# Attention with a routed expert layer: half-size places moved to the front of the expert stage, and normalizations spread over more quads

### What is the reference?

```python
x = x + _layernorm(attention(_layernorm(x), Wq, bq, Wk, bk, Wv, bv))
# second block, on xin = _layernorm(x):
xn = layernorm(xin) * ln_gamma + ln_beta
abel_out = gelu(xn @ abel_w + abel_b)
topw, topi = top_k(xn @ moe_gate_w + moe_gate_b, 2)      # softmax of topw
h = gelu(xn @ ew1[e] + eb1[e])                           # 256 -> 512, expert e
eo = h @ ew2[e] + eb2[e]                                 # 512 -> 256
moe_out = (weighted sum of eo over the 2 experts) @ expm(gens[0]) @ expm(gens[1]) @ expm(gens[2])
gate = sigmoid(concat(abel_out, moe_out) @ gc_w + gc_b)
x = x + _layernorm(xin + abel_out * (1 - gate) + moe_out * gate)
```

### Which lines change?

The table's columns are laid out anew: place 0 is the one that holds a pair or an odd half, places 1 to 7 are the singles, and 8 to 70 the other pairs. The loops of the expert stage unroll their first 12 places instead of the first 4, since size is known there at build time. Separately, ScalarE's four normalizations of the context move from quad 5 (one for each of its four exponentials) to quads 4 and 5 (one for every second exponential), those of x from quad 6 to quads 6 and 7, and those of the context in the step after the last batch's projection from quad 3 to quads 3 and 4.

```diff
-LAST_NORM_CTX, LAST_STATS_AT, LAST_Z_AT = 3, 6, 10
+LAST_NORM_CTX, LAST_STATS_AT, LAST_Z_AT = (3, 4), 6, 10
-NORM_CTX, NORM_X = 5, 6
+NORM_CTX, NORM_X = (4, 5), (6, 7)
...
-    wide = np.concatenate([np.arange(NE), np.arange(NE) * region, np.arange(pairs), pairs + k // 2,
-                           np.zeros(pairs), k % 2 * P, spare]).astype(np.float32)
+    wide = np.concatenate([np.arange(NE), np.arange(NE) * region, [pairs - 1], pairs + k // 2, np.arange(pairs - 1),
+                           [0], k % 2 * P, np.zeros(pairs - 1), spare]).astype(np.float32)
...
+        self.ODDS_AT = 0
...
-                        if q == (LAST_NORM_CTX if s == B else NORM_CTX) and finish:
-                            norm_ctx(s - 2, n)
-                        if q == NORM_X and (not isinstance(s, int) or s + 1 < B):
-                            norm_x(s + 1, 1 - par, n)
+                        at = LAST_NORM_CTX if s == B else NORM_CTX
+                        if q in at and finish and n % 2:
+                            norm_ctx(s - 2, 2 * at.index(q) + n // 2)
+                        if q in NORM_X and s + 1 < B and n % 2:
+                            norm_x(s + 1, 1 - par, 2 * NORM_X.index(q) + n // 2)
...
-            no, before_last, behind = kept.pair_no, NE - 1, slice(z.PAIRS - 1, z.RTILES)
+            no, before_last, behind = kept.pair_no, NE - 1, slice(z.ODDS_AT, z.ODDS_AT + NE)
...
-            for t in range(4):
-                step(t, t, 0)
-            with eng.Fori(1, B - 1) as i:
+            for t in range(12):
+                step(t, t % 4, t // 4)
+            with eng.Fori(3, B - 1) as i:
...
-            return 1 if isinstance(t, int) and t >= z.PAIRS else RB
+            return 1 if isinstance(t, int) and z.ODDS_AT < t <= z.ODDS_AT + z.SINGLES else RB
...
-            return RB * z.PAIRS + t - z.PAIRS if isinstance(t, int) and t > z.PAIRS else RB * t
+            if isinstance(t, int):
+                return RB * t - min(max(t - z.ODDS_AT - 1, 0), z.SINGLES)
+            return RB * t - z.SINGLES
```

### What did one profiled run look like?

How to read it: one execution, slowest core, us unless ns; L and a number is a source line. 1 busy time by engine, 2 the same in 40 slices (tenths; PEclk the granted TensorE clock), 3 DMA queues, 4 the chain that set the end, 5 groups by cost and what they waited for, 6 DMA issues and landing times. The chain is left out here.

```text
span 1722.4 us, 33082 instructions
## 1 busy us (share of the span) xinstructions
PE 1500.2 (87%) x10271; PEld 1033.1 (60%) x10272; DVE 1219.9 (71%) x3678; ACT 891.6 (52%) x1775; POOL 686.2 (40%) x698
## 2 busy tenths in 40 slices
PE   7999999999989999998999898799999999999300
PEld 5755455555545555554555466688888888888200
DVE  5667788888788788878977855456556555566197
ACT  3146766776676677667667664233333333332144
POOL 1011233533443343344244415144444444445277
PEclk9999999999999999999999999899999999999755
DMA  8132244345435434543543347655656565655397
GB/s 219 58 123 69 86 156 148 120 141 173 128 106 179 156 114 137 173 131 111 173 155 111 114 148 240 188 100 117 141 103 149 105 151 103 153 105 102 64 329 222
DMA packets 184174, 241.23 MB, mean 140 GB/s; under 512 B 23464, under 2 KB 154672, under 8 KB 183920
## 3 DMA queue, kind: packets, MB, share of 16 engines
q1 hardware_dynamic: 158464, 204.49, 37.4%
q0 software_dynamic: 25584, 35.15, 12.1%
HBM read 132.21 MB, written 104.72 MB: 138 GB/s over the span
## 5 line engine op out<-in xcount | busy, mean ns | idle before, releaser
L1116 ACT ACTIVATE pexp<-scT 128x512 f32<-128x512 f32 x768 | 436.4, 598 | 244.3 <-PE scT L882 241.9
L1322 DVE TENSOR_REDUCE mx<-work 128x1 f32<-128x320 f32 (+2 forms) x1024 | 500.3, 546 | 53.0 <-PE work L859 52.3
L1931 POOL DMA_INDIRECT y_rows<-rows_add,row_of x135 | 215.4, 1596 | 288.1 <-DMA y_rows<-rows_add,row_of 200.3
L882 PE MATMUL scT<-w 128*128 128x192 bf16 (+3 forms) x1536 | 281.1, 275 | 27.2 <-ACT pexp L1116 22.6
L859 PE MATMUL work<-w 126*128 126x320 bf16 (+4 forms) x1280 | 267.7, 295 | 25.8 <-DVE mx L1322 20.2
L1964 PE MATMUL h_ps<-inT,w1c 128*128 128x256 f32 (+1 forms) x1136 | 248.8, 373 | 4.6 <-DVE inT L2018 2.4
L1977 PE MATMUL o_ps<-w,hT 128*128 x1080 | 246.5, 381 | 5.8 <-ACT hT L1897 5.8
L1905 ACT ACTIVATE rows_add<-rows_out,row_share 128x257 f32<-128x257 f32 x135 | 61.8, 503 | 345.8 <-DVE rows_out L2036 243.9
L1964 PEld LDWEIGHTS h_ps<-inT,w1c 128*128 128x128 f32 x1136 | 210.5, 193 | 33.1 <-issue 3.1
L882 PEld LDWEIGHTS scT<-w 128*128 128x128 bf16 x1536 | 123.3, 97 | 176.3 <-ACT pexp L1116 116.3
L1977 PEld LDWEIGHTS o_ps<-w,hT 128*128 128x128 f32 x1080 | 200.3, 191 | 31.3 <-issue 6.9
(11 more groups left out here) (220 smaller groups left out, 2061.1 us busy)
## 6 DMA issues: line engine op xcount, KB each, us to landing
w<-split_spill SPq DMA_DIRECT2D x384, 128.0 KB, 2.8
split_spill<-split SPq DMA_DIRECT2D x64, 384.0 KB, 3.0
rows_in<-z_rows SPq DMA_DIRECT2D x64, 265.0 KB, 4.8
y_rows<-pre SPq DMA_DIRECT2D x16, 514.0 KB, 5.6
y<-y_rows SPq DMA_DIRECT2D x16, 514.0 KB, 6.6
x_rows<-x SPq DMA_DIRECT2D x16, 512.0 KB, 2.7
abel_rows<-pre SPq DMA_DIRECT2D x16, 512.0 KB, 3.6
abel_in<-abel_rows SPq DMA_DIRECT2D x16, 512.0 KB, 4.5
```

The source lines that it names most:

```text
L882: ins = nc.tensor.matmul(scT[n % 2][:, at:at + hi - lo], tile(kst[par][0:K_EXP, h, :], t), qst[par][0:K_EXP, h, lo:hi], start=True, stop=True)
L1116: nc.scalar.activation(pexp[:, (q * GROUP + n) % NPB, :], scT[n % 2][:, :], ACT.Exp, scale=DH ** -0.5).then_inc(s_exp, 1)
L1322: emptied(nc.vector.reduce_max(mx[:, c:c + 1], bank(s, "max", b, h, t)[:, 0:n], AX_X), s, "max", b, h, t)
L1931: pool.indirect_dma_start(kept.y_rows, bass.IndirectOffsetOnAxis(ap=row_of[n][:, r:r + 1], axis=0), rows_add[n % 2][:, r, :], None, comput ...
```

### How fast was the old version?

| quantity | value |
|---|---|
| time, median of 3 | 1724.65 us |
| the profiled execution, its own time | 1724.25 us |
| its span | 1722.4 us |
| PE busy | 1500.2 us (87%) |
| DVE busy | 1219.9 us (71%) |
| ACT busy | 891.6 us (52%) |
| POOL busy | 686.2 us (40%) |
| indirect scatter-adds into y_rows, 135 | 215.4 us busy; 288.1 us idle before them, 200.3 ended by their own DMA |
| weight loads of the scores (L882), idle before them | 176.3 us, 116.3 ended by ACT's exponentials |
| scatter-adds, first and last start | 1121.0 and 1624.5 us |

### What happened to the run time?

Run time stayed within half a per cent, down by 0.2%.

The kernel after takes 1720.34 us, the kernel before 1724.13 us beside it (medians of 20 runs each): a ratio of 0.998, with a 95% interval of 0.9971 to 0.9989. That is 3.8 us faster, where 12 to 13 were forecast; the time lies at the upper end of the stated range of 1703 to 1721. Profile rows are from one execution of each kernel.

What follows compares the result with a forecast made beforehand. TensorE was taken to bound the pairs and the scatter-adds the tail: 16 us off the tail, less 3 for VectorE and 2 for loads, left 11, plus 1 to 2 from normalizations; 1712 us expected, between 1703 and 1721.

Steps and rivals of the forecast that it cites:

- TensorE bounds the pairs at 7.33 us a place: Expert stage: TensorE, busy for all of the 360 us between 1180 and 1540, paces pairs at 7.33 us a place.
- the scatter-adds bound the singles at the end: Tail of the expert stage: singles are paced by GpSimd's issue and landing, 5.46 us each, against 3.6 on TensorE.
- A pair takes the chain 1.56 x 2 + 3.9 = 7.0 us, a single 5.46: Scatter-adds on GpSimd: 1.56 us per issue and 3.9 for the landing before the next place, two issues for a pair.
- 63 pairs give back the lag of 13 us that the front singles leave: Expert stage: the chain's lag of 7 x 1.9 = 13 us is regained by 63 pairs at 7.33 against 7.0 us.
- TensorE ends near 1604 and a drain of 9.8 us stands behind it: End of the expert stage: 1578.3 + 7 x 3.65 = 1604, then VectorE 1.8, ScalarE 1.0 and scatter-adds 7.0, to 1614.
- The singles in front cost 3 us on VectorE and 2 for the loads: Front places: VectorE's base part of 1.0 us in short places costs 3 us, batch loads in closer succession 2 more.
- the forecast's own 3.65 us for a single: TensorE's time for each of the seven singles, used to place its end near 1604.
- Taking the singles out of the tail brings its end forward by 16 us: Tail of the expert stage: the last landing moves from near 1630 to 1614, 16 us less before costs.
- Spread normalizations gain 1 to 2 us: ScalarE's normalizations: only a little of the 116.3 us score weight loads waited lies in the two quads relieved; 1 to 2 us gained.
- The fear that the last one would hold up the turn behind it: Quad 8: the last normalization stands close before the turn; in the adverse case late normalizations hold TensorE 0.5 us a batch.
- The strongest way to the other side: Expert stage and normalizations: landings over 3.9 us, lasting lag, front stalls, TensorE held; about 1730 us. Slower had chance 0.06.

### Why was the prediction wrong?

The kernel became 3.8 us faster (1720.34 us against 1724.13), where about 12 were forecast. **The main cause of the measured gain is the spreading of ScalarE's normalizations: alone it took 1714.8 us against 1719.8 (ratio 0.9965, 0.9953 to 0.9977). The moved places gave nothing: alone they took 1720.3 against 1719.8 (1.0003, 0.9993 to 1.0013), because the chain of scatter-adds is as long in either order, 503.5 us from the first to the last before and 504.4 after.** Both halves were mis-sized, in opposite directions: 11 us were forecast for the places and 1 to 2 for the normalizations. That the kernel would be faster at all came true through the small half.

The prediction went through these steps. Pairs are the full-size places and singles the seven half-size ones; a bias addition of VectorE marks the end of TensorE's work on a place, and the lag is the time from there to the place's first scatter-add, 3.4 us at the least.

- *TensorE bounds the pairs at 7.33 us a place; the scatter-adds bound the singles at the end.* Only half right. TensorE is busy without a gap and its step is 7.35 us, but the chain (scatter-add, landing, next place) takes 7.40 by itself in the kernel after. It was there before as well, hidden behind a bound that was as long: in the old order the lag fell back to 3.5 to 4.8 us once in every four places through the middle of the stage, so the chain just kept up.
- *A pair takes the chain 1.56 x 2 + 3.9 = 7.0 us, a single 5.46, so each pair gives back 0.3 us.* This is the step that failed. The sum was too high for a quiet place: the last pairs of the kernel after take 6.5 us from place to place and the last singles of the kernel before 4.65. The landing time counts from the start of the issuing instruction and not from its end, so a pair is 1.86 us from its first scatter-add to its second, 3.9 to the landing and 0.7 to the next. It was too low for the mean, which decides: the chain takes 6.7 us in three places of four and 9.3 in the fourth, in which three batch transfers of 512 KB run beside it and landings take 6.9 us, not the median of 3.9. The median of landings says nothing of a tail that comes every fourth time, and the mean is what a chain adds up.
- *63 pairs give back the lag of 13 us that the front singles leave.* They did not. In the kernel after the lag was 12.2 us at place 8 and 13.7 at place 63. Only the last pairs, beside which no batch transfers run, began to catch up, from 15.2 at place 64 to 11.6 at place 69; the last place, whose result comes only 3.5 us behind the one before, had 14.6 again. With the batch transfers cut to a quarter the lag was 5.3 by place 12 and 3.4 at place 68, and the expert stage took 523.2 us instead of 532.0; with two places under way at once in two arrays it took 520.5, and the whole kernel 1704.3 us against 1719.8 for the one before.
- *TensorE ends near 1604 and a drain of 9.8 us stands behind it.* The last bias addition came at 1603.7, but the first load of the last stage 22.6 us behind it. With two places under way it came 12.0 us behind. Most of the forecast's miss in the tail is thus the lag: 10.6 us of the 12.8 between 22.6 and 9.8. The 1603.7 agree partly by chance: the stage began some 5 us sooner than in the trace of before, and the front places lost as much.
- *The singles in front cost 3 us on VectorE and 2 for the loads.* Against the forecast's own 3.65 us for a single this was too small. From the first bias addition to that of place 8 there were 40.2 us, where seven singles of 3.65 and one pair are 32.9: 7.3 us, with TensorE busy for 16.98 of the 20 us between 1120 and 1140. But 2.7 of these are no cost of the new order, since seven singles at the end, with the chain out of the way, took 28.3 us and not the 25.6 of 3.65 each: those within the row took 3.73, but the first two behind the pairs about 6. The 4.6 that are left are near the 5 forecast, and the chain was little of them: with two places under way the 40.2 were still 39.3. With two places under way the stage takes 520.5 us with the singles first and 518.7 with them last; two traces of the same stage differed by up to 2.5 us, so no gain of the order is to be seen there.
- *Taking the singles out of the tail brings its end forward by 16 us.* Part of the old tail was no cost of the singles but lag: at the last pair of the kernel before the chain was already 11.3 us behind the bias addition, and not 3.4 as at the first.
- *Spread normalizations gain 1 to 2 us.* The sign was right, the size was 5.0 us. A normalization takes ScalarE 0.594 us (median of 64, 128x256), as much as one of its exponentials (0.597); four of them in a quad, a group of four exponentials, add 2.4 us to 2.4. The fear that the last one would hold up the turn behind it was right as well: the turns waited for it 32 times instead of 4 (TensorE's matmuls and weight loads together), about 0.4 us a batch, and the 0.34 us gained in each step are what is left over after that.
- *The strongest way to the other side: landings under load, a lag that stays, stalls in front, normalizations that hold TensorE 0.5 us a batch; then about 1730 us.* Its mechanisms were right: landings of 6.9 us beside the batch transfers, a lag of 11 to 15 us to the end, and a hold of 0.4 us a batch. Its price was not: the old order left a chain just as long, and the normalizations gained more than they held up.

What is shown: the halves (by running each alone), the chain as the bound (by breaking it) and the batch transfers as what took its slack (by cutting them). Argued only: that the three transfers delay landings through the shared DMA engines and not in DRAM; no run tells these apart. The Trainium skill, on the page DMA: Bandwidth & Descriptors, in the section Anatomy of one DMA — SWDGE (gpsimd) path, puts the fixed part of such a DMA at about 2.0 us and says that completion latency dominates it, with a fit of 2.0 us and the bytes at 436 GB/s; for the 131 KB of a scatter-add (128 rows of 257 words) that is an estimate of 2.3 us. The traces have a median of 3.9 us from issue to landing, so here the measurement is the longer one, and it decides.

### What carries over to other kernels?

Before work is moved behind or ahead of a chain of dependent transfers, compare mean steps, not medians, and take them place by place: a chain whose step looks 5% shorter than that of the busiest engine may have none of it left once every fourth step meets a burst. A change of order only pays out slack that exists; here breaking the chain is worth about 11 us and taking the burst out of it 6 to 9 in the expert stage, and the order by itself nothing. And short work of an engine that feeds a pipeline can be worth spreading over its steps, even where the last of it then stands right before its reader: here it gained 0.34 us a step net.

### What did the hardware show unasked?

- An accumulating indirect DMA of 128 rows of 257 words landed 3.9 us behind the start of its issue in the median, 4.9 in the mean beside three transfers of 128 KB, and 6.9 beside three of 512 KB, with the DMA engines 0.80 busy at 238 GB/s. A chain of such DMAs, each waiting for the one before, stepped in 4.65 us.
- ScalarE took 0.594 us for a normalization of 128x256 from on-chip memory with a scale and a bias for each partition, and 0.597 for an exponential of 128x512.
- The same kernel before took 1724.1 us in one set of runs and 1719.8 and 1719.0 in two others, more than the gain in question, so times are compared here by ratios within one set.
